# Another written order for TensorE's work in the layer-1 groups of a two-layer cross-attention kernel

## The chip, the cores and the metric

The kernel runs on one core of a Trainium2 chip. Its engines work side by side, each through its own list of instructions in program order, and wait for one another by semaphores. The metric is the device time of one execution in microseconds (us), taken as the median over several runs.

## The reference, cut to what matters

Two layers of cross-attention run on a batch of 8, with 256 rows of 256 features each. In layer 0 the 256 rows of `x` attend to 1601 rows of context and to themselves, followed by an MLP. In layer 1 the 256 rows attend to the 1601 rows of the context with 32 query heads of 8 features and 8 key-value heads. This second attention is where the change lies:

```python
q = hidden_state @ Wq + bq ; k = encoder_hidden_state @ Wk + bk ; v = encoder_hidden_state @ Wv + bv
scores = jnp.einsum('bkgld,bksd->bkgls', q, k) * scale + mask
attn = jax.nn.softmax(scores, axis=-1)
out = jnp.einsum('bkgls,bksd->bkgld', attn, v)
```

## The kernel before, in words

The kernel has five stages: projections, attention of layer 0, a middle part (output projection, MLP, queries of layer 1), attention of layer 1, and a finish. The attention stages go through **groups**: a group is one batch entry and one key-value head with its 4 query heads. Layer 1 has 8 x 8 = 64 groups, unrolled. With the inputs given, the mask is zero, and the short program (`fast_program`, class `Fast`) runs.

For one group TensorE does four kinds of work, and each has a consumer:

- A **scan** (`pair`, line 1061) computes 1024 scores into one of two PSUM buffers. VectorE reads it and keeps the largest (`largest`, lines 1322 and 1326). TensorE may issue a scan when VectorE has read the scan two before it. A group has 13 scans; number 12 covers only the 65 last keys of all rows and is short. The scans run ahead: those of the series of one group belong to the groups that follow. The series begins with scan 10, so that scans 10, 11 and 12 complete one group's maxima and 0 to 9 are those of the next.
- The **maxima** (`maxima_rows`, line 1068): VectorE reduces the scans' results (line 1336), GpSimd splits them into two bf16 pieces, TensorE turns them into rows with one matmul, ScalarE copies the rows out (line 1211), and SyncE's DMA queue (SP) sends them to memory and back into the query tile (lines 754 and 764). They serve the next group's fills. They use the same PSUM bank as the one-bank fills, so TensorE waits until the fill two places before has been read.
- A **fill** (`fill`, line 1099) computes scores again, now with the maxima subtracted, one or two halves of a key block of 128 keys (512 columns each). ScalarE takes the exponential of it (line 1205). There are 17 fills in a group, here f0 to f16, and 18 places with the maxima's; even places hold two halves and write two banks, odd places hold one half and write one bank. A fill waits until the fill two places before has been read by ScalarE. f16 has the 65 last keys alone. f0 waits for the rows of maxima by DMA.
- A **burst** multiplies the exponentials with the values (`products`, line 1111), two key blocks at a time, 16 fp32 matmuls in the trace (8 for the last block). `("own", 0)` is block 0 of the group itself, `("prev", 10)` block 10 of the group before. After block 12 ScalarE copies the result out (line 1216).

The order of these on TensorE is written out by hand as the table `SERIES`: `SCAN`, `FILL` and `ROWS` (the maxima) are taken one after the other from their lists, and the bursts are named. ScalarE's order follows from the same table, but has only fills, the maxima's copy and the copy out in it; VectorE's is the order of the scans. How many scans are ahead (`LEAD`) does not depend on the table.

SP's queue works off, for each group, the loads for a later group as soon as the last fill f16 of the slot's former group is through (18 DMAs), then the stores of the group before, then the maxima rows out, the values in, and the maxima rows back.

In this text the seven stretches from burst to burst are called **intervals**. Interval 1 ends with the burst of prev 10 and 11, and so begins in the series before, at the burst of own 8 and 9; 2 ends with prev 12; 3 with own 0, 1; 4 with own 2, 3; 5 with own 4, 5; 6 with own 6, 7; 7 with own 8, 9.

Of the kernel before, what the change touches and what calls it, by code (L numbers as in the profile page):

```python
# [360 lines left out]
class Plan:  # L361
# [76 lines left out]
    def bank_before(self, n):  # L438

        earlier = [i for i in range(n) if self.BANK[i] == self.BANK[n]]  # L440
        if earlier:
# [9 lines left out]

BURSTS = {1: [("prev", 4), ("prev", 5)], 5: [("own", 0), ("own", 1)], 8: [("own", 2), ("own", 3)]}
SCAN, FILL, ROWS = "scan", "fill", "m"
SERIES = [SCAN, FILL, FILL, ("prev", 10), ("prev", 11),
          FILL, SCAN, FILL, ("prev", 12),
          SCAN, FILL, SCAN, FILL, ("own", 0), ("own", 1),
          FILL, SCAN, SCAN, FILL, FILL, ("own", 2), ("own", 3),
          SCAN, ROWS, FILL, SCAN, FILL, ("own", 4), ("own", 5),
          SCAN, FILL, FILL, SCAN, ("own", 6), ("own", 7),
          FILL, SCAN, SCAN, FILL, FILL, ("own", 8), ("own", 9),  # L460
          FILL, SCAN]


class Fast:
# [6 lines left out]
    def __init__(self, layer):  # L471
# [48 lines left out]
        else:  # L520
            scans, places = iter(range(self.NS)), iter(self.PLACES)
            for x in SERIES:
                self.ORDER.append(("item", next(scans)) if x == SCAN else next(places) if x in (FILL, ROWS) else x)
            assert [x for x in SERIES if x in (FILL, ROWS)].index(ROWS) == self.ROWS_AT
            assert next(scans, None) is None and next(places, None) is None
# [1438 lines left out]
```

How the kernel before makes its waits and increments, by code:

```python
def wait_at_least(eng, sem, b, per_batch, count):  # L47
    if isinstance(b, int):
        if b * per_batch + count > 0:
            eng.wait_ge(sem, b * per_batch + count)
    else:
        eng.wait_ge(sem, b * per_batch + count)
# [80 lines left out]
    def items_done(self, eng, b, kinds):  # L135
        done = b * self.NI + max(n for n, item in enumerate(self.items) if item[:2] in kinds) + 1
        eng.wait_ge(self.piece_step, done * self.STEPS)
        eng.wait_ge(self.item_read, 2 * done)
# [1 line left out]
    def stores_done(self, eng, i, batches):  # L141
        eng.wait_ge(self.stored[i], 16 * self.STORES * batches)
        if not self.rest:
            eng.wait_ge(self.pool_stored[i], 16 * self.POOL_STORES * batches)
# [5 lines left out]
    def sync(self, sp, t, scratch):  # L151
# [14 lines left out]
        def load(b):  # L166
            if b >= 2:
                sp.wait_ge(self.val_psum, (b - 1) * self.NV)
                sp.wait_ge(self.item_psum, (b - 1) * self.NI)
            for i in range(HALVES):
                n = FIRST0 if self.rest else SC
                sp.dma_start(self.hT[b % 2][:, i, 0:n], t["ctxT"][b, i * P:(i + 1) * P, 0:n]).then_inc(self.hT_in[b % 2], 16)
                if not self.rest:
                    sp.dma_start(self.hT[b % 2][:, i, SC:SC + SQ], t["xT"][b, i * P:(i + 1) * P, :]).then_inc(self.hT_in[b % 2], 16)
# [17 lines left out]
                load(b + 2)  # L192
            if not self.rest and b == 0:
                sp.wait_ge(self.bias_done, 5)
                sp.dma_start(scratch["bias0"], self.bias0[:]).then_inc(self.bias_stored, 16)
```

## Time and profile before

| | |
|---|---|
| median of 3 runs | 1904.55 us (1897.84 to 1906.52) |
| the profiled execution, its own time | 1911.32 us |
| its span, first to last instruction | 1909.6 us |
| TensorE matmul busy | 1651.5 us (86%) |
| VectorE busy | 1451.2 us (76%) |
| ScalarE busy | 1259.2 us (66%) |
| GpSimd busy | 245.4 us (13%) |

An engine's busy time is the sum of its instructions; matmuls overlap in the record, and the end of one is modelled. So the starts of TensorE's instructions tell more than their lengths. More than half of the span is layer 1's attention.

### The profile page before, as it was taken

Reading aid. Unit: us, or ns where it says so; the run is one execution under the profiler, and the core shown is the slowest. Engines: PE = TensorE matmul, PEld = TensorE weight load, DVE = VectorE, ACT = ScalarE, POOL = GpSimd, SP = SyncE. Lnnn points to the kernel's source line nnn. Section 1 sums busy time; section 2 is a strip of 40 time slices with the busy share of each in tenths; the row PEclk is TensorE's granted clock in tenths of the full one; section 3 lists DMA queues with packets and bytes.
Section 4 is the critical chain, followed back from the end, with each engine's and each line's share of the span. In section 5 each row is a group of like instructions: output and inputs, shape, how many; then the busy total and the mean of one; then the engine's idle time right before and its main releaser. Section 6 shows DMA issues by size and latency. Waiting matters only on the chain. (4 is left out here: it accounts for less than half of the span.)

```text
span 1909.6 us, 39288 instructions
## 1 busy us (share of the span) xinstructions
PE 1651.5 (86%) x14756; PEld 732.9 (38%) x14756; DVE 1451.2 (76%) x1774; ACT 1259.2 (66%) x1856; POOL 245.4 (13%) x598
## 2 busy tenths in 40 slices
PE   6998599999957987279999999999999999999975
PEld 5666144444424655013333333333333333333324
DVE  4776566676626654289999999999999999999928
ACT  2343167666624652038888888888888888888870
POOL 2444211111132000100000000000000000000004
PEclk9999599999978999559999999999999999999997
DMA  5998445554442221312222222222222222222103
GB/s 162 274 295 234 102 109 113 113 112 104 90 150 69 86 81 41 97 33 41 41 41 41 41 39 41 40 43 40 42 41 40 40 42 38 43 39 41 30 18 95
DMA packets 231844, 151.88 MB, mean 80 GB/s; under 512 B 159749, under 2 KB 205317, under 8 KB 231638
## 3 DMA queue, kind: packets, MB, share of 16 engines
q1 hardware_dynamic: 225366, 133.21, 29.3%
q0 software_dynamic: 6272, 16.00, 2.7%
q8 instruction: 120, 1.97, 0.4%
q14 instruction: 86, 0.70, 0.1%
HBM read 106.21 MB, written 38.70 MB: 76 GB/s over the span
## 5 line engine op out<-in xcount | busy, mean ns | idle before, releaser
L1205 ACT ACTIVATE a_probs<-a_psum 128x1024 f32<-128x1024 f32 (+2 forms) x1376 | 1050.3, 806 | 216.7 <-PE a_psum L1099 105.1
L1322 DVE TENSOR_REDUCE a_m_two<-a_psum 128x1 f32<-128x1024 f32 (+1 forms) x768 | 825.3, 1109 | 169.7 <-PE a_psum L1061 161.9
L1111 PE MATMUL a_psum<-a_probs,a_values 128*32 128x256 f32 (+1 forms) x8192 | 558.2, 387 | 0.1
L1061 PE MATMUL a_psum<-a_keys,a_queries 48*128 48x512 bf16 (+2 forms) x2560 | 445.5, 339 | 103.3 <-DVE a_m_two L1322 36.6
L1099 PE MATMUL a_psum<-a_queries,a_keys 50*128 50x512 bf16 (+1 forms) x1664 | 418.9, 387 | 38.3 <-ACT a_probs L1205 34.1
L1326 DVE TENSOR_REDUCE a_m_two<-a_psum 128x2 f32<-128x1024 f32 (+1 forms) x320 | 350.6, 1112 | 7.0 <-PE a_psum L1061 4.1
L1111 PEld LDWEIGHTS a_psum<-a_probs,a_values 128*32 128x32 f32 (+1 forms) x8192 | 211.1, 109 | 235.2 <-issue 145.4
L1061 PEld LDWEIGHTS a_psum<-a_keys,a_queries 48*128 48x128 bf16 (+1 forms) x2560 | 128.1, 96 | 336.6 <-DVE a_m_two L1322 137.8
L1099 PEld LDWEIGHTS a_psum<-a_queries,a_keys 50*128 50x128 bf16 (+1 forms) x1664 | 108.7, 94 | 290.5 <-ACT a_probs L1205 214.1
L1095 PE MATMUL a_psum<-a_queries,a_keys 99*128 99x256 bf16 x768 | 125.5, 276 | 15.4 <-DMA a_queries<-mrows 8.1
L886 POOL COPY a_values<-a_values_in 128x104 f32<-128x104 f32 (+1 forms) x96 | 33.5, 349 | 810.8 <-PE a_psum L1111 782.9
L1211 ACT CAST a_m_turned<-a_psum 16x128 bf16<-16x128 f32 x96 | 24.0, 250 | 123.2 <-PE a_psum L1068 123.1
L253 PE MATMUL proj_psum<-proj_w_v,proj_hT 128*128 128x64 f32 (+2 forms) x480 | 95.5, 344 | 0.0
L1095 PEld LDWEIGHTS a_psum<-a_queries,a_keys 99*128 99x128 bf16 x768 | 69.5, 98 | 62.1 <-ACT a_probs L1205 30.0
L253 PEld LDWEIGHTS proj_psum<-proj_w_v,proj_hT 128*128 128x128 f32 x480 | 73.9, 202 | 26.3 <-issue 11.0
L284 ACT ACTIVATE proj_xf<-proj_psum,proj_b_k 128x384 f32<-128x384 f32 (+1 forms) x48 | 28.4, 591 | 77.1 <-PE proj_psum L242 52.5
L321 DVE TENSOR_TENSOR proj_vals<-proj_psum,proj_b_v 128x320 f32<-128x320 f32 (+1 forms) x64 | 29.9, 467 | 49.7 <-PE proj_psum L253 49.7
L1589 PE MATMUL mid_psum<-mid_norm_T,mid_w 128*128 128x512 f32 x128 | 62.0, 631 | 4.4 <-ACT mid_cubic L1641 3.8
L218 POOL DMA_DIRECT2D qp<-proj_pc_q x96 | 56.9, 601 | 55.9 <-DVE proj_pc_q L312 42.5
L1599 PE MATMUL mid_psum<-mid_w,mid_hidden 128*128 128x256 f32 x256 | 59.6, 387 | 1.6 <-DVE mid_x L1725 1.6
L1599 PEld LDWEIGHTS mid_psum<-mid_w,mid_hidden 128*128 128x128 f32 x256 | 49.4, 195 | 14.7 <-issue 5.5
L242 PE MATMUL proj_psum<-proj_hT,proj_w_k 128*128 128x384 f32 x128 | 48.3, 501 | 0.0
(123 smaller groups left out, 930.5 us busy)
## 6 DMA issues: line engine op xcount, KB each, us to landing
a_keys<-kp SPq DMA_DIRECT2D x768, 26.0 KB
proj_hT<-in_ctxT SPq DMA_DIRECT2D x16, 800.5 KB, 9.1
mid_mask<-in_mask SPq DMA_DIRECT2D x16, 800.5 KB, 4.4
kp<-proj_pc_k SPq DMA_DIRECT2D x32, 288.0 KB, 4.2
a_keys<-kp SPq DMA_DIRECT2D x32, 288.0 KB
v<-proj_vals POOLq DMA_DIRECT2D x8, 768.0 KB, 4.9
a_keys<-kp SPq DMA_DIRECT2D x32, 192.0 KB
a_queries<-qp SPq DMA_DIRECT2D x32, 192.0 KB
```

The source lines that it names most:

```text
L218: pool.dma_start(dst[:, c:c + n, :], self.pc["q0"][b % 2][lo:lo + 64, G // 2, pc:pc + 1, :].to_broadcast([64, n, SQ]))\
L242: mm = nc.tensor.matmul(bank, self.w[kind][:, i, o * P:(o + 1) * P], self.hT[b % 2][:, i, c:c + cols], start=(i == 0), stop=(i == HALVES - 1))
L253: mm = nc.tensor.matmul(self.psum[:, self.PB + count % self.PB, at:at + cols], self.hT[b % 2][:, i, kb * P:(kb + 1) * P], self.w_v[:, i, c ...
L1061: mm = nc.tensor.matmul(max_psum[:, n % 2, i, at:at + keys_n], queries[slot][r0:r1, j, qb * P:(qb + 1) * P], keys[slot][r0:r1, j % KH, k0: ...
L1095: mm = nc.tensor.matmul(buf[:, a, (j % 2) * SQ:(j % 2 + 1) * SQ], keys[n][0:EXTRA + 3, j, k0:k0 + rows], queries[n][0:EXTRA + 3, j, :], st ...
L1099: mm = nc.tensor.matmul(buf[0:rows, a, :], keys[n][lo:hi, 0, k0:k0 + rows], queries[n][lo:hi, 2 * part:2 * part + 2, :].rearrange("p a q - ...
L1111: mm = nc.tensor.matmul(out_psum[32 * j:32 * j + 32, :], values[G % 2][0:rows, fast.FIRST // P + kb, j % KH, :], probs_ring[0:rows, 2 * kb ...
L1205: nc.scalar.activation(probs_ring[0:rows, halves[0]:halves[-1] + 1, :], buf[0:rows, 0:len(halves), :], ACT.Exp).then_inc(probs_ready, 1)
L1322: ins = dve.tensor_reduce(m_two[:, G % 2, jq, at:at + 1], buf, AX.XY, ALU.max)
L1326: ins = dve.tensor_reduce(largest_of.unsqueeze(3), buf.rearrange("p i (j k) -> p i j k", k=keys_n), AX.X, ALU.max)
L1589: mm = nc.tensor.matmul(up_ps[:, n % 2, :], w_1[:, i, f * P:(f + 1) * P], turned["Y"][:, c % 2, i, :], start=(i == 0), stop=(i == HALVES - 1))
L1599: mm = nc.tensor.matmul(down_ps[:, 0:H], hidden[:, c % 2, f, k * P:(k + 1) * P], w_2[:, f, :], start=(f == 0), stop=(f == NF - 1))
```

## The change: what it does

Only the table of layer 1 changes. Each series still has 13 scans, 17 fills, the maxima and 13 key blocks, and the lists they are taken from are the same; the order of the bursts is the same.

```diff
-SERIES = [SCAN, FILL, FILL, ("prev", 10), ("prev", 11),
-          FILL, SCAN, FILL, ("prev", 12),
+SERIES = [FILL, SCAN, ("prev", 10), ("prev", 11),
+          FILL, SCAN, SCAN, FILL, FILL, ("prev", 12),
           SCAN, FILL, SCAN, FILL, ("own", 0), ("own", 1),
           FILL, SCAN, SCAN, FILL, FILL, ("own", 2), ("own", 3),
-          SCAN, ROWS, FILL, SCAN, FILL, ("own", 4), ("own", 5),
-          SCAN, FILL, FILL, SCAN, ("own", 6), ("own", 7),
-          FILL, SCAN, SCAN, FILL, FILL, ("own", 8), ("own", 9),
-          FILL, SCAN]
+          ROWS, SCAN, FILL, SCAN, FILL, ("own", 4), ("own", 5),
+          FILL, SCAN, SCAN, FILL, FILL, ("own", 6), ("own", 7),
+          FILL, SCAN, FILL, SCAN, ("own", 8), ("own", 9),
+          FILL]
```

Only TensorE's order differs; the other four engines' lists of instructions are the same, row by row. In the rows below, L1061 is a scan (two matmuls of 512 columns; eight of 65 for the short one), L1099 a fill (one matmul for each half), L1111 a burst (8 or 4 products) and L1068 the maxima. Neighbours of one kind stand together, so that `L1061 ... x4` is two scans.

TensorE's order before, from the burst that ends interval 4 to the one that ends interval 6:

```order
L1111 MATMUL a_psum<-a_probs,a_values 32x256 x8
L1061 MATMUL a_psum<-a_keys,a_queries 128x512 x2
L1068 MATMUL a_psum<-a_ident_b,a_m_pieces 16x128
L1099 MATMUL a_psum<-a_queries,a_keys 128x512 x2
L1061 MATMUL a_psum<-a_keys,a_queries 128x512 x2
L1099 MATMUL a_psum<-a_queries,a_keys 128x512
L1111 MATMUL a_psum<-a_probs,a_values 32x256 x8
L1061 MATMUL a_psum<-a_keys,a_queries 128x512 x2
L1099 MATMUL a_psum<-a_queries,a_keys 128x512 x3
L1061 MATMUL a_psum<-a_keys,a_queries 128x512 x2
L1111 MATMUL a_psum<-a_probs,a_values 32x256 x8
```

The same place in the changed kernel:

```order
L1111 MATMUL a_psum<-a_probs,a_values 32x256 x8
L1068 MATMUL a_psum<-a_ident_b,a_m_pieces 16x128
L1061 MATMUL a_psum<-a_keys,a_queries 128x512 x2
L1099 MATMUL a_psum<-a_queries,a_keys 128x512 x2
L1061 MATMUL a_psum<-a_keys,a_queries 128x512 x2
L1099 MATMUL a_psum<-a_queries,a_keys 128x512
L1111 MATMUL a_psum<-a_probs,a_values 32x256 x8
L1099 MATMUL a_psum<-a_queries,a_keys 128x512 x2
L1061 MATMUL a_psum<-a_keys,a_queries 128x512 x4
L1099 MATMUL a_psum<-a_queries,a_keys 128x512 x3
L1111 MATMUL a_psum<-a_probs,a_values 32x256 x8
```

The maxima moved from behind interval 5's first scan to directly behind the burst, and interval 6 went from scan, two fills, scan to fill, two scans, two fills.

TensorE's order before, intervals 1 and 2 with the bursts around them (f16 is the row with 65x512):

```order
L1111 MATMUL a_psum<-a_probs,a_values 32x256 x8
L1099 MATMUL a_psum<-a_queries,a_keys 65x512
L1061 MATMUL a_psum<-a_keys,a_queries 128x512 x4
L1099 MATMUL a_psum<-a_queries,a_keys 128x512 x3
L1111 MATMUL a_psum<-a_probs,a_values 32x256 x8
L1099 MATMUL a_psum<-a_queries,a_keys 128x512 x2
L1061 MATMUL a_psum<-a_keys,a_queries 128x512 x2
L1099 MATMUL a_psum<-a_queries,a_keys 128x512
L1111 MATMUL a_psum<-a_probs,a_values 32x256 x4
```

The same place in the changed kernel:

```order
L1111 MATMUL a_psum<-a_probs,a_values 32x256 x8
L1099 MATMUL a_psum<-a_queries,a_keys 65x512
L1099 MATMUL a_psum<-a_queries,a_keys 128x512 x2
L1061 MATMUL a_psum<-a_keys,a_queries 128x512 x2
L1111 MATMUL a_psum<-a_probs,a_values 32x256 x8
L1099 MATMUL a_psum<-a_queries,a_keys 128x512
L1061 MATMUL a_psum<-a_keys,a_queries 128x512 x2
L1061 MATMUL a_psum<-a_keys,a_queries 128x65 x8
L1099 MATMUL a_psum<-a_queries,a_keys 128x512 x3
L1111 MATMUL a_psum<-a_probs,a_values 32x256 x4
```

Interval 1 lost a scan and a fill (f1), interval 2 gained both: f1 and the short scan now stand behind the burst of prev 10 and 11. The next group's f0 stands directly behind f16.

## Rows read from the trace of the kernel before

**Rows 1.** Busy time by engine, steady part of layer 1; then granted clock, DMA share, GB/s

```profile
852.71:1806.00 953.29, 896.89 (x9811) 310.28 (x9808) 884.78 (x843) 821.46 (x1143) 53.80 (x240) 1.00 0.21 40
```

**Rows 2.** Waits, 900 to 1800 us: total us, times, longest us

```profile
DVE a_m_two L1322 <- PE a_psum L1061: 62.0, 171, 0.4
...
PE a_psum L1099 <- ACT a_probs L1205: 27.0, 57, 0.5
...
PE a_psum L1061 <- DVE a_m_two L1322: 16.8, 57, 0.3
```

**Rows 3.** TensorE's timeline over one group: start, length, instruction, idle time before

```profile
1221.22 1.07 PE L1111 MATMUL a_psum<-a_probs,a_values 128*32 128x256 f32 x16
1222.22 0.39 PE L1099 MATMUL a_psum<-a_queries,a_keys 50*128 50x512 bf16 x2
1222.45 0.38 PE L1061 MATMUL a_psum<-a_keys,a_queries 48*128 48x512 bf16 x2
1222.67 0.38 PE L1099 MATMUL a_psum<-a_queries,a_keys 50*128 50x512 bf16 x1
1222.98 0.64 PE L1111 MATMUL a_psum<-a_probs,a_values 65*32 65x256 f32 x8
1223.55 0.31 PE L1061 MATMUL a_psum<-a_keys,a_queries 48*128 48x65 bf16 x8
1223.73 0.39 PE L1099 MATMUL a_psum<-a_queries,a_keys 50*128 50x512 bf16 x2
...
1224.77 1.07 PE L1111 MATMUL a_psum<-a_probs,a_values 128*32 128x256 f32 x16
1225.77 0.39 PE L1099 MATMUL a_psum<-a_queries,a_keys 50*128 50x512 bf16 x2
...
1227.28 0.39 PE L1099 MATMUL a_psum<-a_queries,a_keys 50*128 50x512 bf16 x2 [0.47 <-ACT a_probs L1205]
1227.60 1.07 PE L1111 MATMUL a_psum<-a_probs,a_values 128*32 128x256 f32 x16
1228.61 0.39 PE L1061 MATMUL a_psum<-a_keys,a_queries 48*128 48x512 bf16 x2
1228.93 0.22 PE L1068 MATMUL a_psum<-a_ident_b,a_m_pieces 128*16 128x128 bf16 x1
1229.08 0.39 PE L1099 MATMUL a_psum<-a_queries,a_keys 50*128 50x512 bf16 x2
...
1229.83 1.07 PE L1111 MATMUL a_psum<-a_probs,a_values 128*32 128x256 f32 x16
...
1231.81 1.07 PE L1111 MATMUL a_psum<-a_probs,a_values 128*32 128x256 f32 x16
...
1234.66 1.07 PE L1111 MATMUL a_psum<-a_probs,a_values 128*32 128x256 f32 x16
1235.66 0.40 PE L1099 MATMUL a_psum<-a_queries,a_keys 50*65 50x512 bf16 x1
...
1236.20 0.93 PE L1099 MATMUL a_psum<-a_queries,a_keys 50*128 50x512 bf16 x3
1237.06 1.07 PE L1111 MATMUL a_psum<-a_probs,a_values 128*32 128x256 f32 x16
```

**Rows 4.** ScalarE's timeline in interval 4: exponentials of f6, f7 and f8

```profile
1226.20 2.53 ACT L1205 ACTIVATE a_probs<-a_psum 128x1024 f32<-128x1024 f32 x3 [0.35 <-PE a_psum L1099]
```

**Rows 5.** VectorE's timeline: scans 11 and 12; scans 3 and 4

```profile
1222.88 1.83 DVE L1326 TENSOR_REDUCE a_m_two<-a_psum 128x2 f32<-128x1024 f32 x2
...
1229.04 2.36 DVE L1322 TENSOR_REDUCE a_m_two<-a_psum 128x1 f32<-128x1024 f32 x2 [0.26 <-PE a_psum L1061]
```

**Rows 6.** Timeline at the layer's start: maxima rows back, first fill

```profile
833.08 0.52 SPq L764 DMA_DIRECT2D a_queries<-mrows  x2
...
834.70 1.03 PE L1099 MATMUL a_psum<-a_queries,a_keys 50*128 50x512 bf16 x3 [1.29 <-DMA a_queries<-mrows]
```

**Rows 7.** SP's timeline in the group of Rows 3: maxima rows back

```profile
1232.73 0.71 SPq L764 DMA_DIRECT2D a_queries<-mrows  x2
```

## The prediction, made before the changed kernel had run

> **What bounds the kernel now.** I first read the busy time of layer 1's steady part, then the table of waits, then TensorE's own timeline over one group.
>
> From one burst of prev 10 and 11 to the next, 1221.22 to 1237.06, a group takes 15.84 us [rows 3], and each of the waits named below comes 57 or 171 times in 900 us, that is once or three times per 15.8 us [rows 2]: every group is like the others. In a share of 15.84 us VectorE is busy 884.78 / 953.29 x 15.84 = 14.70 us and ScalarE 13.65 us [rows 1]. TensorE's 14.90 us overlap in the record, so I count its starts. The clock granted is 1.00 [rows 1], its upper level of 2.4 GHz, before and during all this.
>
> No engine is full. VectorE comes nearest, and it idles for TensorE's scans three times a group, 62.0 / 57 = 1.09 us together; TensorE idles for ScalarE (0.47 us) and for VectorE (0.29 us) [rows 2]. The reader is to see a ring: a fill two places on waits for the exponential, behind that fill stands a burst of 1 us, and behind the burst the scan that VectorE wants. The group's time is thus the sum of seven intervals, each either TensorE's own steps or a chain over ScalarE. From burst to burst they now take [rows 3]: interval 1 2.40, 2 1.76, 3 1.79, 4 2.83, 5 2.23, 6 1.98, 7 2.85, sum 15.84 us.
>
> **TensorE's steps, start to start** [rows 3]. Full burst to whatever follows 1.00; burst of 8 to the next 0.57. Fill of two halves to scan 0.23, scan to fill 0.22, one-half fill to burst 0.31, two-half fill to burst 0.32, short scan to fill 0.18. Scan to maxima 0.32, maxima to fill 0.15. The matmuls of a two-half fill and of a scan run side by side, which is why 1024 columns cost as little as 512.
>
> **What a wait costs.** A fill that starts at 1225.77 has its exponential at 1226.20, 0.43 later; three exponentials (two halves, one, two) take 2.53, so one of two halves takes 1.02 and the next one starts 0.92 behind it, and one half takes 0.59 [rows 4]. The exponential of f6 ends at 1227.22 and f8 starts at 1227.28 [rows 3], 0.06 later. VectorE starts 0.43 behind a scan (1228.61 to 1229.04); two scans take 2.36, one of them 1.22 with the next 1.14 behind it; the short one takes about 0.69 [rows 5]. For TensorE's wait on VectorE I take the same 0.06.
>
> **The change, interval by interval.**
>
> Interval 1 is now f16, f0, one scan: 1.00 + 0.23 + 0.23 + 0.31 = 1.77 (before 2.40). It has no wait left: the pair f0, f1, whose second stood behind ScalarE, is apart. Fill to fill I set at 0.23; TensorE gave 0.22 to 0.24 for every other change between forms of 512 columns.
>
> Interval 2 got the second scan and the fill: f1, two scans, f2, f3. f3 needs the exponential of f1. f1 starts at 1.00 behind the burst, its exponential at 1.43 (that of f0 is through by then: f16 at -0.77, its exponential -0.34 to 0.16, f0's to 1.08 for a follower), ends at 2.02, f3 at 2.08, burst at 2.39. TensorE's own steps give 1.00 + 0.22 + 0.22 + 0.18 + 0.22 + 0.31 = 2.15, so the wait sets it: 2.39 (before 1.76).
>
> Interval 3 has the same order as before, without a wait 0.57 + 0.22 + 0.23 + 0.22 + 0.31 = 1.55. Scan 0 needs scan 11 read: issued at 1.22 behind the burst before, read from 1.65 to 2.87, scan 0 at 2.93 or up to 0.1 later, since it also checks its loads; TensorE could at 2.96. Scan 1 needs the short scan read, 2.79 to 3.48, so 3.54; TensorE could at 3.41. One-half fill at 3.76, burst at 4.07. That is 1.68, to 1.79 if nothing is gained; I take 1.69.
>
> Interval 4 keeps its order and its chain over ScalarE (1.00 + 0.43 + 1.02 + 0.06 + 0.32): 2.83.
>
> Interval 5 has the maxima first: 1.00 to the maxima, 0.15 to the scan, then 0.22 + 0.23 + 0.22 + 0.31 = 2.13 (before 2.23). The maxima behind a burst and the scan behind the maxima are in no row. The nearest: 1.00 is what every instruction behind a full burst takes, 0.15 what a fill behind the maxima takes, and scans have the fills' form. Bounds: 0.10 less if the maxima cost no change of form behind a burst (0.32 - 0.22 is what they cost behind a scan), 0.17 more if the scan starts only 0.32 behind them.
>
> Interval 6 becomes what interval 4 is: 2.83 (before 1.98). Its second scan waits for VectorE: scans 4 and 5 are issued at 1.15 and 1.60 of interval 5, read 1.58 to 2.72 and 2.72 to 3.94; the scan starts at 4.00, 1.87 into interval 6, the one-half fill at 2.09, all before the 2.51 at which the exponential lets the last fill go. So this new wait hides behind the chain over ScalarE.
>
> Interval 7 gets a scan between each pair of fills: 1.00 + 0.22 + 0.22 + 0.23 + 0.31 = 1.98 (before 2.85); its waits of 0.29 on VectorE and of a fill on ScalarE go.
>
> Sum: 1.77 + 2.39 + 1.69 + 2.83 + 2.13 + 2.83 + 1.98 = 15.62, so 0.22 us less per group. VectorE's work of 12 x 1.14 + 0.69 + some 0.15 for the maxima's reduction, 14.5 us, still fits, with gaps of 1.1 us in place of 1.3.
>
> Of 64 groups the first two start up, and the last has no scans; 61 x 0.22 = 13.4 us. At the start f0 now stands before scan 10 instead of behind it: f0 waits for its rows either way (1.29 us [rows 6]), the scan comes up to 2 us later for VectorE, but the next scans come earlier; I set nothing, bounds -1 and +1 us. The profiled execution took 1911.32 us, 1.7 more than its span and 0.4% over the median of the runs; 1911.3 becomes 1897.9, and the median 1904.55 becomes 1891.
>
> **A rule against the row.** Behind a scan the maxima start 0.10 later than a fill would [rows 3]. The Trainium skill, TensorEngine Tiling (Array Packing), Key Properties, says that a change of tiling mode, not of tile alone, drains TensorE. Bursts (128*32 in the rows) and maxima (128*16) both load 128 rows with at most 32 columns, scans and fills (48*128, 50*128) half the rows with 128; by that rule the maxima behind a burst would need no drain and interval 5 would take 2.03, the group 15.52 and the kernel 1885. No row here has the maxima behind a burst.
>
> **Rivals.**
>
> *The maxima ride in the burst's form.* As bounded above, 0.10 less in interval 5: 0.32 per group, 19.5 us, 1885. For it: the 0.10 that scan to maxima costs over scan to fill. Against: they wait for GpSimd's pieces first, and 16 columns need not be the burst's 32. Chance 0.15.
>
> *The gain stays in the seams.* If each new neighbourhood costs a little (f16 to f0, scan to short scan, maxima to scan, scan 0 at its old 1.79), 0.17 + 0.10 come back and the group takes 15.76 to 15.84: 1899 to 1905, no change. For it: three seams in no row. Against: the steps of 0.22 hold for every pair there is. Chance 0.22.
>
> *The rows of maxima come back too late; slower.* f0 now follows f16 directly. SP's chain (loads, stores, rows out and back) starts at f16 and must end before the next group's f0. From f16 to that f0 it has 15.84 + 0.54 = 16.38 us now [rows 3], and 15.62 + 0.23 = 15.85 then. Rows go back at 1232.73 [rows 7]; at the layer's start the fill began 1.62 us behind that issue [rows 6], here 0.2 more for the longer issue, so they are there at 1234.55, 1.65 us before f0. Of this 0.53 goes; 1.1 us stay. Beyond that every us costs 61: with the chain 1.5 us longer the group takes 16.0 and the kernel 1915. Against: SP's issues do not depend on TensorE's order. Chance 0.08.
>
> *The change fills VectorE.* Then the group would fall to 14.5 us and the kernel to 1820; three chains over ScalarE of 2.4 to 2.8 us per two scans forbid it. Chance 0.02.
>
> **Numbers.** The forecast has 0.53. The range goes from the ride in the burst's form to the seams: 1884 to 1904. A difference below 0.5%, 9.5 us, cannot be told from no change here: the forecast at 0.7% is over it with some 0.95 of its chance, a gain of less than 0.155 us per group is under it. Faster 0.68, same 0.24, slower 0.08.
>
> **What would show it.** The group's period 15.62 in the starts of the bursts; TensorE's wait on ScalarE before f1 gone, one before f3 of 0.2 us, one before f13 of 0.2 to 0.3 after a wait of the second scan on VectorE; 1.15 from burst to the scan behind the maxima; no wait on DMA at f0. Wrong would make it: a step behind the maxima of more than 0.2, a DMA wait at f0, or a burst of own 0, 1 that waits for ScalarE's copy out.

## The result, and the profile after

| | before | changed |
|---|---|---|
| median | 1904.32 us (1897.84 to 1906.52, 4 runs) | 1881.85 us (1879.95 to 1883.90, 4 runs) |
| profiled execution, its span | 1911.32 us, 1909.6 us | 1883.04 us, 1881.3 us |
| one group of layer 1 | 15.84 us | 15.49 us |

The changed kernel takes 0.9887 of the time before, with a 95% interval of 0.9866 to 0.9907: 22.5 us less, where the prediction had 13.4. A group takes 0.35 us less (15.837 to 15.491), and 61 times that is 21.1 us. The 1.4 us that are left lie inside the interval.

TensorE's timeline of the changed kernel over one group, from the burst of own 8 and 9 to the next one (start, length, instruction, idle time before it), answers to [rows 3]:

```profile
1204.54 1.07 PE L1111 MATMUL a_psum<-a_probs,a_values 128*32 128x256 f32 x16
1205.54 0.62 PE L1099 MATMUL a_psum<-a_queries,a_keys 50*65 50x512 bf16 x3
1205.79 0.59 PE L1061 MATMUL a_psum<-a_keys,a_queries 48*128 48x512 bf16 x2
1206.31 1.07 PE L1111 MATMUL a_psum<-a_probs,a_values 128*32 128x256 f32 x16
...
1207.89 0.88 PE L1099 MATMUL a_psum<-a_queries,a_keys 50*128 50x512 bf16 x3
1208.70 0.64 PE L1111 MATMUL a_psum<-a_probs,a_values 65*32 65x256 f32 x8
...
1210.38 1.07 PE L1111 MATMUL a_psum<-a_probs,a_values 128*32 128x256 f32 x16
...
1213.21 1.07 PE L1111 MATMUL a_psum<-a_probs,a_values 128*32 128x256 f32 x16
1214.10 0.22 PE L1068 MATMUL a_psum<-a_ident_b,a_m_pieces 128*16 128x128 bf16 x1
1214.25 0.39 PE L1061 MATMUL a_psum<-a_keys,a_queries 48*128 48x512 bf16 x2
...
1215.22 1.07 PE L1111 MATMUL a_psum<-a_probs,a_values 128*32 128x256 f32 x16
...
1217.10 0.39 PE L1061 MATMUL a_psum<-a_keys,a_queries 48*128 48x512 bf16 x2 [0.26 <-DVE a_m_two L1326]
...
1218.06 1.07 PE L1111 MATMUL a_psum<-a_probs,a_values 128*32 128x256 f32 x16
...
1220.03 1.07 PE L1111 MATMUL a_psum<-a_probs,a_values 128*32 128x256 f32 x16
```

The starts of the eight bursts give the seven intervals:

| interval | 1 | 2 | 3 | 4 | 5 | 6 | 7 | sum |
|---|---|---|---|---|---|---|---|---|
| before [rows 3] | 2.40 | 1.76 | 1.79 | 2.83 | 2.23 | 1.98 | 2.85 | 15.84 |
| predicted | 1.77 | 2.39 | 1.69 | 2.83 | 2.13 | 2.83 | 1.98 | 15.62 |
| measured | 1.77 | 2.39 | 1.68 | 2.83 | 2.01 | 2.84 | 1.97 | 15.49 |

Six of the seven came as predicted, to 0.01 us. Interval 5 is 0.12 shorter, and 0.11 of that lies ahead of the maxima: they start 0.89 behind the burst (1213.21 to 1214.10), not 1.00. The scan follows at 0.15, as predicted.

The waits of the changed kernel, 900 to 1800 us (total us, times, longest us), answer to [rows 2]:

```profile
DVE a_m_two L1326 <- PE a_psum L1061: 38.3, 116, 0.4
PE a_psum L1061 <- DVE a_m_two L1322: 15.5, 58, 0.3
PE a_psum L1061 <- DVE a_m_two L1326: 15.4, 58, 0.3
DVE a_m_two L1322 <- PE a_psum L1061: 12.9, 58, 0.2
```

TensorE's fills no longer have a row for ScalarE; that such a wait can be there without a row is shown further down. VectorE's idle time for scans is (38.3 + 12.9) / 58 = 0.88 us per group (1.09 before). By this table TensorE waits for VectorE twice a group, 0.27 each time: for the second scans of intervals 4 and 6, which now have the same order. There is no row of a fill that waits for a DMA.

Busy time in the steady part, in the columns of [rows 1]:

```profile
852.71:1806.00 953.29, 909.40 (x10014) 311.51 (x10006) 892.14 (x857) 838.61 (x1172) 55.19 (x248) 1.00 0.21 40
```

This stretch was cut for the kernel before. In the changed kernel the scans end some 10 us before it does, so it shows too little of VectorE: 892.14 / 953.29 x 15.49 = 14.50 us per group. Over the 61 full groups alone, 850.01 to 1794.98, VectorE is busy 891.18 of 944.97 us, 14.61 per group, where the prediction had 14.5. No engine is full. The granted clock is 1.00, as in [rows 1].

### The profile page after: what moved, and what is told of

Same layout as the page of the kernel before. It is cut to its first block and busy times, and to the rows that moved or that the text cites. A ratio compares the mean times of both kernels' runs of the same rounds, so it can differ in the third digit from the quotient of the medians.

```text
span 1881.3 us, 39288 instructions
## 1 busy us (share of the span) xinstructions
PE 1640.0 (87%) x14756; PEld 724.5 (39%) x14756; DVE 1445.9 (77%) x1774; ACT 1257.3 (67%) x1856; POOL 245.3 (13%) x598
## 3 DMA queue, kind: packets, MB, share of 16 engines
q8 instruction: 120, 1.97, 0.4%
## 5 line engine op out<-in xcount | busy, mean ns | idle before, releaser
L1061 PE MATMUL a_psum<-a_keys,a_queries 48*128 48x512 bf16 (+2 forms) x2560 | 482.7, 339 | 109.8 <-DVE a_m_two L1322 35.3
L1111 PE MATMUL a_psum<-a_probs,a_values 128*32 128x256 f32 (+1 forms) x8192 | 557.4, 387 | 0.1
L1099 PE MATMUL a_psum<-a_queries,a_keys 50*128 50x512 bf16 (+1 forms) x1664 | 414.4, 385 | 16.9 <-ACT a_probs L1205 3.9
L1111 PEld LDWEIGHTS a_psum<-a_probs,a_values 128*32 128x32 f32 (+1 forms) x8192 | 210.9, 109 | 254.3 <-issue 164.6
L1061 PEld LDWEIGHTS a_psum<-a_keys,a_queries 48*128 48x128 bf16 (+1 forms) x2560 | 138.1, 95 | 340.9 <-DVE a_m_two L1322 141.4
L1099 PEld LDWEIGHTS a_psum<-a_queries,a_keys 50*128 50x128 bf16 (+1 forms) x1664 | 100.6, 94 | 258.5 <-ACT a_probs L1205 178.7
```

What stands on the lines that cost most here:

```text
L1061: mm = nc.tensor.matmul(max_psum[:, n % 2, i, at:at + keys_n], queries[slot][r0:r1, j, qb * P:(qb + 1) * P], keys[slot][r0:r1, j % KH, k0: ...
L1099: mm = nc.tensor.matmul(buf[0:rows, a, :], keys[n][lo:hi, 0, k0:k0 + rows], queries[n][lo:hi, 2 * part:2 * part + 2, :].rearrange("p a q - ...
L1111: mm = nc.tensor.matmul(out_psum[32 * j:32 * j + 32, :], values[G % 2][0:rows, fast.FIRST // P + kb, j % KH, :], probs_ring[0:rows, 2 * kb ...
```

## The experiments

The theory after this result: each interval is either a sum of TensorE's steps or a chain over ScalarE or VectorE, as predicted, and the maxima behind a burst cost 0.11 less than taken; the reason is supposed to be that behind a burst they need no change from the bursts' form (128 rows, at most 32 columns) to the scans' form (half the rows, 128 columns). The rivals: the maxima's place is worth only the 0.10 of the prediction and the rest comes from elsewhere; the short load of 16 columns, not the form, lets the maxima start early; the parts add up, so that each is worth the same in either kernel.

### The maxima back behind the scan

In the changed kernel:

```diff
-          ROWS, SCAN, FILL, SCAN, FILL, ("own", 4), ("own", 5),
+          SCAN, ROWS, FILL, SCAN, FILL, ("own", 4), ("own", 5),
```

> The changed kernel with the maxima put back behind interval 5's first scan; all else as changed. Theory (the maxima behind a burst spare two changes of form, and interval 5 of the changed order is TensorE's own steps): interval 5 goes from 2.01 back to 2.23 us, scan to maxima 0.32, the group from 15.49 to 15.70 us, the kernel to about 1895 us, ratio to the kernel before 0.995. Rival (the third of the gain that the prediction missed comes from elsewhere, the seam of the maxima is worth what the prediction gave it, 0.10): the group takes 15.59, the kernel 1888.

Measured: 1895.54 us (median of 9), 0.9965 of the kernel before (0.9946 to 0.9984). The group takes 15.71 us. TensorE's timeline in interval 5:

```profile
1216.11 1.07 PE L1111 MATMUL a_psum<-a_probs,a_values 128*32 128x256 f32 x16
1217.11 0.39 PE L1061 MATMUL a_psum<-a_keys,a_queries 48*128 48x512 bf16 x2
1217.43 0.22 PE L1068 MATMUL a_psum<-a_ident_b,a_m_pieces 128*16 128x128 bf16 x1
1217.59 0.39 PE L1099 MATMUL a_psum<-a_queries,a_keys 50*128 50x512 bf16 x2
...
1218.34 1.07 PE L1111 MATMUL a_psum<-a_probs,a_values 128*32 128x256 f32 x16
```

The steps of [rows 3] are back: 1.00, 0.32, 0.15, and the interval takes 2.23. So in the changed kernel the place of the maxima is worth 15.71 - 15.49 = 0.22 us per group, 13.4 us over 61 groups. The medians of the two kernels differ by 13.7, but they were taken at different times, beside 1901.98 and 1904.32 us of the kernel before; the group's time is the better measure.

### The maxima alone, in the kernel before

```diff
-          SCAN, ROWS, FILL, SCAN, FILL, ("own", 4), ("own", 5),
+          ROWS, SCAN, FILL, SCAN, FILL, ("own", 4), ("own", 5),
```

> The kernel before with one move alone: the maxima directly behind the burst of own 2, 3. Theory (intervals gain only where TensorE's own steps set them; in the old order VectorE reads scans 3 to 7 without a gap, and the maxima in front of scan 3 make that row start 0.04 later): the group stays at 15.78 to 15.86 us, ratio 0.998 to 1.002, although interval 5 alone gets shorter by 0.1 to 0.2; the next intervals give it back as a longer wait of a scan on VectorE. Rival (the seam is worth 0.2 us a group in any order): the group 15.62, the kernel 13 us faster, ratio 0.993.

Measured: 1904.33 us (median of 10), 1.0016 of the kernel before (1.0004 to 1.0028), and the group takes 15.84 us. TensorE's timeline in intervals 5 and 6, then VectorE's of the scans between:

```profile
1216.47 1.07 PE L1111 MATMUL a_psum<-a_probs,a_values 128*32 128x256 f32 x16
1217.36 0.22 PE L1068 MATMUL a_psum<-a_ident_b,a_m_pieces 128*16 128x128 bf16 x1
1217.51 0.39 PE L1061 MATMUL a_psum<-a_keys,a_queries 48*128 48x512 bf16 x2
...
1218.48 1.07 PE L1111 MATMUL a_psum<-a_probs,a_values 128*32 128x256 f32 x16
...
1220.36 0.39 PE L1061 MATMUL a_psum<-a_keys,a_queries 48*128 48x512 bf16 x2
...
1220.68 1.07 PE L1111 MATMUL a_psum<-a_probs,a_values 128*32 128x256 f32 x16
```

```profile
1217.94 2.36 DVE L1322 TENSOR_REDUCE a_m_two<-a_psum 128x1 f32<-128x1024 f32 x2 [0.29 <-PE a_psum L1061]
1220.22 1.22 DVE L1326 TENSOR_REDUCE a_m_two<-a_psum 128x2 f32<-128x1024 f32 x1
```

Interval 5 falls from 2.23 to 2.01 here too, with the same 0.89, and interval 6 grows from 1.98 to 2.20. VectorE has read the two scans of interval 5 at 1217.94 + 2.36 = 1220.30, and the second scan of interval 6 starts at 1220.36, 0.06 later. It is the last thing ahead of the burst, so the burst waits with it. What interval 5 gains is given back in interval 6.

### The maxima with 64 columns, and with 32

The maxima's matmul loads 16 columns. In these two kernels it loads 48 or 16 further columns of zeros; the rows that are read are the same. For 64 columns, in the changed kernel (the memory for the zeros is set once, ahead of the layer):

```diff
-        m_pieces = sb("m_pieces", [P, 2, NJ], BF16)
+        m_wide = sb("m_pieces", [P, 2 * NJ if L0 else 64], BF16)
+        m_pieces = m_wide[:, 0:2 * NJ].rearrange("p (c j) -> p c j", c=2)
...
+        rows_wide = rows_psum if L0 else psum[0:64, 6, 0:P]
...
-                    nc.tensor.matmul(rows_psum, m_pieces[:].rearrange("p c j -> p (c j)"), ident_b[:], start=True, stop=True)\
+                    nc.tensor.matmul(rows_wide, m_wide[:], ident_b[:], start=True, stop=True)\
```

> The changed kernel with the maxima's matmul loading 64 columns, 48 of them zeros, in place of 16; ScalarE copies the same 16 rows. Theory (the maxima behind a burst are early because they load at most 32 columns with all rows, the burst's form): with 64 columns the form changes, the maxima start 1.00 us behind the burst in place of 0.89, interval 5 takes 2.12 and the group 15.59. Rival (they are early because 16 columns load fast): the start moves by the longer load alone, under 0.04 us, and the group stays below 15.53.

> The same with 32 columns, 16 of them zeros. Theory of the form: still the burst's form, start 0.89 behind the burst, group 15.49. Rival of the load: some 0.01 to 0.02 us later than with 16 columns, less than half of what 64 columns cost.

Measured: 1888.68 us with 64 columns and 1882.71 with 32, one run each, beside 1901.98 of the kernel before. TensorE's timeline behind the burst, with 64 columns and then with 32 (the lines stand two lower in these kernels):

```profile
1213.73 1.07 PE L1113 MATMUL a_psum<-a_probs,a_values 128*32 128x256 f32 x16
1214.73 0.24 PE L1070 MATMUL a_psum<-a_ident_b,a_m_pieces 128*64 128x128 bf16 x1
1214.91 0.39 PE L1063 MATMUL a_psum<-a_keys,a_queries 48*128 48x512 bf16 x2
```

```profile
1213.23 1.07 PE L1113 MATMUL a_psum<-a_probs,a_values 128*32 128x256 f32 x16
1214.12 0.22 PE L1070 MATMUL a_psum<-a_ident_b,a_m_pieces 128*32 128x128 bf16 x1
1214.27 0.39 PE L1063 MATMUL a_psum<-a_keys,a_queries 48*128 48x512 bf16 x2
```

With 32 columns, twice the load, nothing changes: 0.89, and a group of 15.49. With 64 the maxima start 1.00 behind the burst and the scan 0.18 behind them; interval 5 takes 2.15 and the group 15.63. That is 0.03 to 0.04 more than was expected of this run, and 0.03 of it is the scan, which follows these wider maxima at 0.18 in place of 0.15. So it is not the load of 16 columns that is short. The step lies between 32 and 64 columns, which are the bursts' own width and one beyond it.

The Trainium skill, TensorEngine Tiling (Array Packing), Key Properties, says that TensorE drains when the tiling mode changes and not when only the tile does; these 0.89 and 1.00 agree with it. Whether the 0.11 us are a drain, or something else that more than 32 columns bring, no run here separates.

### Interval 6 with its scans apart

```diff
-          FILL, SCAN, SCAN, FILL, FILL, ("own", 6), ("own", 7),
+          FILL, SCAN, FILL, SCAN, FILL, ("own", 6), ("own", 7),
```

> The changed kernel with interval 6 as fill, scan, fill, scan, fill in place of fill, two scans, two fills. Theory (interval 6 is set by the chain fill, exponential, second next fill; the second scan's wait on VectorE lies inside it): 2.83 us again, the group 15.49. Rival (the wait of the second scan of a pair is on the path, since all behind it is queued): interval 6 gets shorter by up to 0.2 and the group 15.3 to 15.4.

Measured: 1882.8 us (one run, beside 1901.81 of the kernel before), and the group takes 15.49 us. TensorE's timeline of interval 6:

```profile
1214.88 1.07 PE L1111 MATMUL a_psum<-a_probs,a_values 128*32 128x256 f32 x16
...
1216.76 0.39 PE L1061 MATMUL a_psum<-a_keys,a_queries 48*128 48x512 bf16 x2
1217.40 0.39 PE L1099 MATMUL a_psum<-a_queries,a_keys 50*128 50x512 bf16 x2 [0.25 <-ACT a_probs L1205]
1217.72 1.07 PE L1111 MATMUL a_psum<-a_probs,a_values 128*32 128x256 f32 x16
```

The interval takes the same 2.84. The last fill's wait for ScalarE is now in the record, where the wait of the second scan for VectorE stood. So that wait of 0.27 costs nothing in the changed kernel: the chain over ScalarE ends later.

### The old intervals 6 and 7

In the changed kernel:

```diff
-          FILL, SCAN, SCAN, FILL, FILL, ("own", 6), ("own", 7),
-          FILL, SCAN, FILL, SCAN, ("own", 8), ("own", 9),
+          SCAN, FILL, FILL, SCAN, ("own", 6), ("own", 7),
+          FILL, SCAN, SCAN, FILL, FILL, ("own", 8), ("own", 9),
           FILL]
```

> The changed kernel with the old order in intervals 6 and 7 (scan, two fills, scan; fill, two scans, two fills). Before, the two took 4.82 us together, changed 4.80. Theory (they are not worth their lengths alone: with the old order VectorE's row of reads runs from scan 3 to scan 8 and the scan in interval 7 waits for it, so that what interval 5 has won comes back): interval 6 takes 2.17 in place of 1.98, interval 7 2.85, the group 15.7 to 15.8, the kernel 1899. Rival (intervals add up as in a table): the group 15.51, the kernel 1883.

Measured: 1901.98 us (one run, beside 1901.81), group 15.80. TensorE's bursts:

```profile
1221.71 1.07 PE L1111 MATMUL a_psum<-a_probs,a_values 128*32 128x256 f32 x16
...
1223.90 1.07 PE L1111 MATMUL a_psum<-a_probs,a_values 128*32 128x256 f32 x16
...
1226.75 1.07 PE L1111 MATMUL a_psum<-a_probs,a_values 128*32 128x256 f32 x16
```

Interval 6 takes 2.19, as with the maxima alone, where the kernel before had 1.98; interval 7 takes its old 2.85. Interval 6 loses what interval 5 gained, and again for VectorE: it has read the scan two places before at 1223.53, and the last scan of interval 6 starts at 1223.58. Interval 1 grows too, from 1.77 to 1.84 (1226.75 to 1228.59). Parts that added up would have left the group at about 15.5.

### The old intervals 1 and 2

```diff
-SERIES = [FILL, SCAN, ("prev", 10), ("prev", 11),
-          FILL, SCAN, SCAN, FILL, FILL, ("prev", 12),
+SERIES = [SCAN, FILL, FILL, ("prev", 10), ("prev", 11),
+          FILL, SCAN, FILL, ("prev", 12),
...
-          FILL]
+          FILL, SCAN]
```

> The changed kernel with the old order in intervals 1 and 2. Before, the two took 4.16 us together, changed 4.16. Theory: interval 1 now has fill, two scans, two fills with the chain over ScalarE in full, 2.8 us, interval 2 1.76, so the group takes 15.9 to 16.0 and the kernel is slower than the one before, 1908 to 1915. Rival (intervals add up as in a table): the group 15.5, the kernel 1882.

Measured: 1915.88 us (one run, beside 1901.81), group 16.04, more than before the change. TensorE's timeline of interval 1, from the burst of own 8 and 9, then VectorE's of the scan two places before the second one:

```profile
1215.74 1.07 PE L1111 MATMUL a_psum<-a_probs,a_values 128*32 128x256 f32 x16
...
1217.83 0.39 PE L1061 MATMUL a_psum<-a_keys,a_queries 48*128 48x512 bf16 x2 [0.47 <-DVE a_m_two L1326]
...
1218.58 1.07 PE L1111 MATMUL a_psum<-a_probs,a_values 128*32 128x256 f32 x16
```

```profile
1216.56 1.22 DVE L1326 TENSOR_REDUCE a_m_two<-a_psum 128x2 f32<-128x1024 f32 x1
```

With the new interval 7 the two scans of that interval come late in it, and the old interval 1 sends two more right behind the burst. VectorE cannot read them as fast (it is through with the one two places before at 1216.56 + 1.22 = 1217.78), the second waits 0.47 and starts at 1217.83, and two fills stand behind it: interval 1 takes 2.84 instead of 1.77. The expectation had the length right and the cause wrong: it named the chain over ScalarE, and the row shows VectorE. The group and the kernel came out slightly above the expected 16.0 and 1915.

### A series with short bursts

The intervals could be computed, so I looked for a better ring with them. A burst of one block lets a scan follow after 0.57 in place of 1.00. This series has nine bursts, counted in the table, five of them of one block (the expectation says ten and six, and three bursts more where there are two); the fills, the scans and the maxima are the same as before.

```diff
+SERIES = [FILL, FILL, SCAN, ("prev", 10),
+          SCAN, FILL, ("prev", 11), ("prev", 12),
+          FILL, SCAN, FILL, SCAN, ("own", 0),
+          FILL, SCAN, FILL, ("own", 1),
+          FILL, SCAN, FILL, SCAN, ("own", 2), ("own", 3),
+          ROWS, FILL, SCAN, FILL, ("own", 4),
+          SCAN, FILL, FILL, SCAN, ("own", 5),
+          FILL, SCAN, FILL, ("own", 6), ("own", 7),
+          SCAN, FILL, FILL, SCAN, ("own", 8), ("own", 9)]
```

> Another series: ten bursts in place of seven, six of them of one key block, the fills of a pair that wait for one another's exponentials apart, the maxima directly behind a burst. Theory (what is left to win is TensorE's idling in fills behind ScalarE and VectorE's behind bursts; a burst of one block costs 0.57, so three bursts more cost about 0.4 us of TensorE, which is paid by waits that go): laid out with the measured steps the group takes 14.8 us, the kernel about 1840, ratio 0.967. Rival (each burst more costs its changes of form on the path): 15.49 + 0.4, no better than the kernel before, 1904.

Measured: 1838.32 us (median of 4, 1836.11 to 1840.27), 0.9665 of the kernel before (0.9638 to 0.9692). It is also below the changed kernel's 1881.85. TensorE's bursts of prev 10 in two groups, 14.81 us apart; then busy time in the steady part (columns as in [rows 1]); then VectorE's wait for scans, 900 to 1800 us:

```profile
1216.32 0.64 PE L1112 MATMUL a_psum<-a_probs,a_values 128*32 128x256 f32 x8
...
1231.13 0.64 PE L1112 MATMUL a_psum<-a_probs,a_values 128*32 128x256 f32 x8
```

```profile
852.71:1750.00 897.29, 892.51 (x9882) 301.77 (x9870) 881.53 (x849) 826.77 (x1151) 53.33 (x240) 1.00 0.21 42
```

```profile
DVE a_m_two L1327 <- PE a_psum L1062: 10.9, 58, 0.2
```

VectorE is busy 881.53 of 897.29 us, 98% of the stretch (before 884.78 of 953.29, 93%), and it idles for scans 0.2 us per group where it idled 1.09. Now VectorE is the bound.

## Where the prediction was off, and what of it held

**The ring of seven intervals** held: six came as laid out, the sum was off by the seventh, and the experiments moved the group the way that the intervals do. The kernel gained 22.5 us where the sum had 13.4.

**Intervals 1, 2 and 3** came at 1.77, 2.39 and 1.68 for 1.77, 2.39 and 1.69. The wait before f1 is gone. One of 0.2 before f3 was to show, and the table of waits has none by that name. But f3 is the last of the three matmuls from 1207.89, and starts at 1207.89 + 0.88 - 0.39 = 1208.38. The exponential of f1 is the first of these on ScalarE's timeline:

```profile
1207.73 2.11 ACT L1205 ACTIVATE a_probs<-a_psum 128x512 f32<-128x512 f32 x3 [0.25 <-PE a_psum L1099]
```

By the 0.59 of one half it ends at 1208.32, and f3 follows 0.06 later, as f8 did in the kernel before. So the chain over ScalarE sets the interval; two matmuls of f2, recorded as 0.39 long each, cover most of the wait. Interval 3 has a wait without a row as well, on VectorE, as laid out in the prediction. These are VectorE's reads of scans 11 and 12, and TensorE's scan 1:

```profile
1207.96 1.83 DVE L1326 TENSOR_REDUCE a_m_two<-a_psum 128x2 f32<-128x1024 f32 x2 [0.25 <-PE a_psum L1061]
```

```profile
1209.85 0.39 PE L1061 MATMUL a_psum<-a_keys,a_queries 48*128 48x512 bf16 x2
```

The short scan is read at 1209.79, and scan 1 starts 0.06 later, 3.54 behind the burst of 1206.31, as predicted.

**Interval 5** holds the step that failed, "1.00 to the maxima". It measured 0.89. That the interval is a sum of TensorE's steps was right, its one term was mis-sized: 0.11 x 61 = 6.7 us of the 9.1 us between forecast and result. Of the rest, 1.0 us is hundredths in the intervals, and 1.4 lie outside the 61 groups. The text argued that 1.00 is what every instruction behind a full burst takes; but every such row has a scan or a fill as its successor, and those differ from the burst in form. The run with 64 columns puts the term back, and with it a group of 15.63 for the predicted 15.62. This is the rival in which the maxima ride in the burst's form; it had 15.52 and 1885, and its bound of 0.10 was there. The measured 1881.85 is 3.2 us below even that: 1.6 are hundredths (0.346 us per group for 0.32), 1.4 lie outside the groups, and 0.2 is the median before (1904.32 for 1904.55). The range had left 1 us there, less than the spread of the runs.

The rival had 0.15 of the chance and should have had more. The prediction says that no row has the maxima behind a burst, but the trace of the kernel before has one. At the layer's end, in the last group but one, the scan in front of the maxima is missing, and TensorE's timeline reads:

```profile
1829.19 1.07 PE L1111 MATMUL a_psum<-a_probs,a_values 128*32 128x256 f32 x16
1830.08 0.22 PE L1068 MATMUL a_psum<-a_ident_b,a_m_pieces 128*16 128x128 bf16 x1
```

That is 0.89, at a granted clock of 1.00, the number that was wanted. The rows held a weaker hint too: a burst of 16 matmuls takes 1.00 to the next instruction, one of 8 takes 0.57 [rows 3]. So 8 matmuls more cost 0.43, and 2 x 0.57 - 1.00 = 0.14 of each burst does not grow with its matmuls, so that up to 0.14 can be the seam behind it.

**Intervals 6 and 7** came at 2.84 and 1.97 for 2.83 and 1.98. The wait of 0.26 on VectorE is there, and the run with the scans apart shows that it hides behind ScalarE's chain, as the text said. The wait of 0.2 to 0.3 that was to show before f13 has no row either. It is hidden like the one before f3: the three fill matmuls from 1217.33 take 0.80 in the record, so f13 starts at 1217.74, where TensorE's own steps allow 1217.56. Interval 4 has the same wait on VectorE, which the text did not name; it costs nothing there either, since the interval keeps its 2.83.

**The parts do not add up.** One by one, undone in the changed kernel, they cost 0.22 (maxima), 0.30 (intervals 6 and 7) and 0.55 us (intervals 1 and 2), 1.08 together (from periods that are not rounded); all undone at once cost 0.35. The maxima's place alone gains nothing in the kernel before. That supports the prediction's way, the whole ring laid out at once, over one price per edit.

**The rivals.** The gain that stays in the seams falls (by its own terms, 0.17 + 0.10 on 15.62, it reached 15.89 and 1908, not 15.84 and 1905): f16 to f0, scan to short scan and maxima to scan cost what was set or less, and interval 3 came at 1.68, not 1.79. The rows of maxima come back in time: their return was issued at this row of SP's timeline

```profile
1218.44 0.72 SPq L764 DMA_DIRECT2D a_queries<-mrows  x2
```

and by the 1.82 us of the prediction they are there at 1220.26, 1.0 us before f0, which stands 0.23 behind f16 of 1221.03; no fill waits for a DMA. A full VectorE did not come with this change, but did with the short bursts.

**The layer's start**, where nothing was set, with bounds of -1 and +1 us, gained 1.9 us in the two traces: from the maxima's matmul to the first burst of prev 10 and 11 it takes 25.87 us before (831.08 to 856.95) and 23.93 changed (826.08 to 850.01). The 61 groups from there gain the 21.1 us, and what follows them takes 28.74 us in both. The prediction's clock of 1.00 does not hold at this start. The granted clock is 0.50 there, the lower level of 1.2 GHz, up to 851.64 before and 843.40 changed, and 0.98 or more from then on; in that time three full bursts ran before the change and two after it, at 1.93 us each in place of 1.07. So before the change interval 6 of the first group still lay at the lower level, and took 3.69 us in place of 1.98. In other runs the clock rose at other places, with the maxima alone already ahead of the second burst, in the changed kernel with the maxima back only behind the third, so no run here shows that the order decides it.

**Still open**: whether the 1.4 us outside the groups belong to the change, to the clock at the layer's start or to the spread of the runs; and what in 64 columns costs the 0.11.

## What to carry to other kernels

Price a step of TensorE by the pair of instructions, not by the one before, and look for the pair in the whole trace, the ends of a loop included, where the order is another. Rows of one burst length hide how much of it is the seam; two lengths bound it. In a ring of engines that wait for one another, lay out every interval of the changed order: an interval's gain is kept only if the next scan or fill was not waiting for a reader, so the same edit was worth 0.00 us per group in one order and 0.22 in another. Once the ring's sum gives the group to about 0.1 us, use it to search: that gave 3.4%, where the change under study gave 1.1%.

## What the runs showed of the hardware that I had not expected

Maxima of 16 or 32 columns start 0.89 us behind a burst of 16 matmuls with 32 columns, maxima of 64 columns and every scan or fill 1.00 us. If the change of form is the cause, it has a price on each side of the maxima: 0.11 from burst to scan (1.00 against 0.89) and 0.10 from scan to maxima (0.32 against 0.22). With the maxima directly behind the burst both go, which is 0.21 of the 0.22 that interval 5 gained; the prediction had counted the 0.10 alone.
